# Two attentions that start from x before it is normalised, and joints without products of zeros on TensorE

**Profiler page.** How to read it: one execution, slowest core, us unless ns; L and a number is a source line. 1 busy time by engine, 2 the same in 40 slices (tenths; PEclk the granted TensorE clock), 3 DMA queues, 4 the chain that set the end, 5 groups by cost and what they waited for, 6 DMA issues and landing times.

```text
span 138.7 us, 2222 instructions; the slowest of 8 cores (129.1 to 138.7 us)
## 1 busy us (share of the span) xinstructions
PE 129.0 (93%) x824; PEld 92.6 (67%) x824; DVE 75.5 (54%) x207; ACT 74.9 (54%) x177; POOL 15.9 (11%) x31
## 2 busy tenths in 40 slices
PE   5979999789999988999999999899998999989993
PEld 2438874249975737785328986589984678469992
DVE  1587964984165555863497226384324676546311
ACT  3057956654404233943977870288474276268850
POOL 1184000000034034000000001100005300300000
PEclk9999999999999999988888888888888888888888
DMA  3999999999999992000000000000000000000001
GB/s 92 288 299 305 312 326 315 329 343 341 357 323 354 318 367 100 0 0 5 0 0 0 0 5 5 0 0 5 2 0 0 0 5 0 5 0 5 0 0 40
DMA packets 2029, 16.80 MB, mean 121 GB/s; under 512 B 224, under 2 KB 736, under 8 KB 992
## 3 DMA queue, kind: packets, MB, share of 16 engines
q1 hardware_dynamic: 1584, 13.73, 30.6%
q0 software_dynamic: 144, 2.62, 5.4%
q10 hardware_dynamic: 288, 0.26, 0.7%
HBM read 16.49 MB, written 0.13 MB: 120 GB/s over the span
## 4 chain that ended last, share of the span: by engine, by line
PE 66%; DMA 18%; ACT 5%; DVE 4%; issue 2%; POOL 2%; SPq 1%; POOLq 0%; DVEq 0%
DMA w_up<-in_w_up 18%; PE ps L596 13%; PE ps L466 8%; PE ps L347 6%; PE ps L495 6%; PE ps L502 6%; PE ps L646 3%; PE ps L428 3%; PE ps L631 3%; PE ps L358 2%; PE ps L362 2%; ACT disp_t L738 2%; PE ps L588 2%; PE ps L591 1%; PE ps L351 1%
## 5 line engine op out<-in xcount | busy, mean ns | idle before, releaser
L466 PE MATMUL ps<-w_up,slots_t 128*64 128x512 f32 x64 | 16.4, 653 | 0.7 <-DMA w_up<-in_w_up 0.7
L596 PE MATMUL ps<-act_hi,ffw_hi 128*128 128x256 f32 x64 | 13.2, 312 | 0.4 <-ACT act_hi L867 0.4
L362 PE MATMUL ps<-zeros 128*128 128x512 f32 x20 | 11.3, 715 | 1.5 <-DVE zeros L1023 1.5
L596 PE MATMUL ps<-act_lo,ffw_hi 128*128 128x256 f32 x64 | 12.6, 306 | 0.0
L596 PEld LDWEIGHTS ps<-act_hi,ffw_hi 128*128 128x128 f32 x64 | 10.9, 219 | 1.1 <-ACT act_hi L867 0.8
L466 PEld LDWEIGHTS ps<-w_up,slots_t 128*64 128x64 f32 x64 | 4.5, 145 | 9.7 <-issue 9.4
L596 PEld LDWEIGHTS ps<-act_lo,ffw_hi 128*128 128x128 f32 x64 | 10.8, 219 | 0.0
L1138 DVE TENSOR_TENSOR act_lo<-act_whole,act_hi 128x256 fp32r<-128x256 f32 x16 | 6.8, 424 | 6.4 <-ACT act_whole L882 5.6
L1064 DVE SCALAR_TENSOR_TENSOR gate_up<-ps,rz_s,w_up 128x512 f32<-128x512 f32 x8 | 6.0, 751 | 7.3 <-PE ps L466 7.0
L495 PE MATMUL ps<-w_down,hmid_t 128*64 128x128 f32 x128 | 8.6, 292 | 0.6 <-ACT hmid_t L808 0.6
L882 ACT ACTIVATE act_whole<-ps,late 128x256 f32<-128x256 f32 x16 | 7.1, 485 | 3.5 <-PE ps L596 3.5
(11 more groups left out here) (194 smaller groups left out, 245.7 us busy)
## 6 DMA issues: line engine op xcount, KB each, us to landing
w_up<-in_w_up SPq DMA_DIRECT2D x1, 3072.0 KB, 16.2
w_up<-in_w_up SPq DMA_DIRECT2D x2, 1536.0 KB, 22.6
ffw<-in_ffw SPq DMA_DIRECT2D x1, 2816.0 KB, 45.5
w_down<-in_w_down SPq DMA_DIRECT2D x2, 1280.0 KB, 29.3
ffw_hi<-in_ffw POOLq DMA_DIRECT2D x1, 2560.0 KB, 15.6
late<-in_late SPq DMA_DIRECT2D x1, 1186.0 KB, 33.6
disp<-in_slot_embeds SPq DMA_DIRECT2D x2, 256.0 KB, 5.0
first<-in_first ACTq DMA_DIRECT2D x1, 194.5 KB, 4.6
```

Of the source, the lines that this page charges most:

```text
L362: pe.matmul(ps[:, bank, :], zeros[:, 0:P], zeros[:], start=True, stop=True, skip_group_check=True)
L466: mm = pe.matmul(ps[e * SLOTS:e * SLOTS + SLOTS, 4 + t % HALF_T, :], slots_t[:, t * P + e * SLOTS:t * P + e * SLOTS + SLOTS], w_up[:, t, e ...
L596: return pe.matmul(ps[:, 4 * layer + o, 0:SEQ], w[:, at:at + P], view(part[:, layer, k, :]), start=k == 0 and part is act_hi, stop=k == HK ...
```

**Starting point.**

| what | before |
|---|---|
| median of 3 runs, us | 140.62 (140.15 to 140.78) |
| the profiled execution, its own time, us | 140.49 |
| its span on the slowest core (core 5), us | 138.7 |
| span of core 0 and of core 4, us | 129.1, 138.0 |
| mean granted clock of cores 0 to 3, 6 and 7 | 1.000 |
| mean granted clock of cores 4 and 5 | 0.891, 0.890 |
| TensorE busy on core 5, us | 129.0 |
| VectorE, ScalarE and GpSimd busy, us | 75.5, 74.9, 15.9 |
| share of TensorE in the chain that ended last | 66% |
| long products with zeros, passes and busy us (L362) | 20, 11.3 |
| short products with zeros, passes and busy us (L358) | 29, 8.1 |

**Task.**

```python
x = x + 0.5 * moe(ln(x))          # m0: soft mixture, 16 experts x 64 slots
x = x + linear_attention(ln(x))   # la: elu+1 features, 16 heads of 8
x = x + 0.5 * moe(ln(x))          # m1: the same weights as m0
x = x + 0.5 * ternary_ffn(ln(x))  # f0: hidden width 512
x = x + favor_attention(ln(x))    # fa: 32 positive random features a head
x = x + 0.5 * ternary_ffn(ln(x))  # f1: the same weights as f0

# linear attention (q, k, v from Wqkv)
q, k = elu(q) + 1, elu(k) + 1
out = (q @ (k.T @ v)) / (q @ k.sum(tokens) + 1e-6) @ Wproj.T + bproj
# favor attention, features of q and k
xw  = einsum("bhtd,hmd->bhtm", x, proj)
phi = exp(xw - max(xw)) * exp(-0.5 * sum(x * x)) + 1e-6
# mixture
dispatch, combine = softmax over tokens, softmax over slots
eout = (gelu(slots @ Wg + bg) * (slots @ Wu + bu)) @ Wd + bd
```

**Modification.** All counts of products with zeros behind the first stage's front become 0; the long ones at the start go from four to three, and those for tokens, rows and slots stay. Both attentions turn x itself as soon as it is there: VectorE builds `centre` (identity minus 1/128), TensorE multiplies with it the k and v weights of the first attention and the q, k and v weights of the second, ScalarE writes them back, and the deviation of a token is applied as a scale behind the product. Queries of the first attention still come from the normalised z. The biases of two up tiles come as rows of their own and are spread over the slots by two products; the weight loads are cut differently. The constant in the second attention's denominators is put in by a product, in place of a step of VectorE.

```diff
 DOWN_BIAS, DOWN = 4 * D, 5 * D
-UP_LOADS = ((0, 4), (4, 6), (6, 8))
-DOWN_LOADS = ((0, 4), (4, 8))
-LOADS = (("up", 0), ("up", 1), ("up", 2), ("down", 0), ("down", 1))
+UP_LOADS = ((0, 4), (4, 6), (6, 7), (7, 8))
+DOWN_LOADS = ((0, 2), (2, 4), (4, 8))
+SPREAD = (6, 7)
+SPREAD_ROWS = 2 * len(SPREAD)
+LOADS = (("up", 0), ("up", 1), ("up", 2), ("up", 3), ("down", 0), ("down", 1), ("down", 2))
 HEADS, HD = 16, 8
 FEAT = 32
 HF = HEADS * FEAT
...
 
 
-WARM = {"start": 4, "tokens": 4, "rows": 2, "slots": 2, "m0": 3, "la_sums": 2, "la": 4, "m1": 3, "f0": 4, "fa_sums": 2, "fa": 9}
+WARM = {"start": 3, "tokens": 4, "rows": 2, "slots": 2, "m0": 0, "la_sums": 0, "la": 0, "m1": 0, "f0": 0, "fa_sums": 0, "fa": 0}
...
-                sp.dma_start(dst[:, a:b, :].rearrange("p t n -> p (t n)"), ins[f"w_{part}{n}"]).then_inc(sem(f"ld_{part}{n}"), 16)
+                width = UP_BIAS if part == "up" and a in SPREAD else dst.shape[2]
+                sp.dma_start(dst[:, a:b, 0:width], ins[f"w_{part}{n}"].rearrange("p (t n) -> p t n", n=width)).then_inc(sem(f"ld_{part}{n}"), 16)
...
                 if st == "m0":
-                    pe.wait_ge(sem("zeros"), 1)
-                    keep_clock_long(0, WARM["start"])
+                    pe.wait_ge(sem("filled"), 1)
+                    keep_clock_long(7, WARM["start"])
+                    pe.wait_ge(sem("ld_bias"), 16)
+                    for j in range(len(SPREAD)):
+                        pe.matmul(ps[:, j, :], bias_rows[:, 2 * FE + j * P:2 * FE + j * P + P], bias_rows[:, 0:2 * FE], start=True, stop=True)\
+                            .then_inc(sem("bias_spread"), 1)
                     pe.wait_ge(sem("slot_var"), 1)
-                    keep_clock(0, WARM["tokens"])
+                    keep_clock(7, WARM["tokens"])
                     pe.wait_ge(*reached("m0_var", PER))
-                    keep_clock(0, WARM["rows"])
+                    keep_clock(7, WARM["rows"])
                     pe.wait_ge(sem("ld_first"), 16)
...
+                if st == "m0":
+                    pe.wait_ge(sem("ld_late"), 16)
+                    pe.wait_ge(sem("filled"), 3)
+                    pe.matmul(ps[:, 1, 0:2 * D], centre[:], lt("wqkv")[:, D:3 * D], start=True, stop=True).then_inc(sem("centred"), 1)
+                else:
+                    pe.matmul(ps[:, 3, 0:3 * D], centre[:], lt("fw")[:, 0:3 * D], start=True, stop=True).then_inc(sem("centred"), 1)
                 keep_clock_long(2, WARM[st])
 
...
@@ -534,21 +554,28 @@
 
                     pe.matmul(ps[:, QK_BANKS[k], :], lt("wqk_rows")[:, k * D:k * D + D], lt("proj_bd"), start=True, stop=True).then_inc(sem("qk_feat_ps"), 1)
 
-                turn_tokens(st, (0, 7))
-                pe.wait_ge(sem("ld_late"), 16)
-                wqkv = lt("wqkv")
-                for i in range(PER):
-                    pe.wait_ge(sem(f"{st}_zt"), i + 1)
-                    pe.matmul(ps[:, 2 + i, 0:D], la_zt[:, half(i)], wqkv[:, D:2 * D], start=True, stop=True).then_inc(sem(f"{st}_keys"), 1)
+                wqkv, fw = lt("wqkv"), lt("fw")
+                for i in range(PER):
+                    pe.wait_ge(sem("m0_x"), i + 1)
+                    turn(ps[:, 4 + i, 0:P], x[:, i, :]).then_inc(sem(f"{st}_xturned"), 1)
+                for k in range(2):
+                    mm = pe.matmul(ps[:, 6, half(k)], fw[:, k * D:k * D + D], centre[:], start=True, stop=True)
+                mm.then_inc(sem("centred"), 1)
+                for i in range(PER):
+                    pe.wait_ge(sem(f"{st}_xt"), i + 1)
+                    pe.matmul(ps[:, 2 + i, 0:D], la_xt[:, half(i)], wqkv[:, D:2 * D], start=True, stop=True).then_inc(sem(f"{st}_keys"), 1)
+                for i in range(PER):
+                    mm = pe.matmul(ps[:, 0, half(i)], la_xt[:, half(i)], wqkv[:, 2 * D:3 * D], start=True, stop=True)
+                mm.then_inc(sem(f"{st}_values"), 1)
+                turn_tokens(st, (4, 7))
+                pe.wait_ge(sem(f"{st}_zt"), PER)
                 pe.matmul(ps[:, 1, 0:SEQ], wqkv[:, 0:D], la_zt[:], start=True, stop=True).then_inc(sem(f"{st}_queries"), 1)
-                for i in range(PER):
-                    mm = pe.matmul(ps[:, 7, half(i)], la_zt[:, half(i)], wqkv[:, 2 * D:3 * D], start=True, stop=True)
-                mm.then_inc(sem(f"{st}_values"), 1)
-                pe.wait_ge(sem("den_rows"), 3)
-                for i in range(PER):
-                    pe.matmul(ps[:, 4 + i, 0:D + HEADS], den_rows[:, 0:P], den_rows[:, P:], start=True, stop=False, skip_group_check=True)
-                pe.wait_ge(sem(f"{st}_v"), 1)
-                pe.wait_ge(sem("la_ones"), 1)
+                pe.wait_ge(sem("pool_const"), 6)
+                for i in range(PER):
+                    pe.matmul(ps[:, 4 + i, 0:D + HEADS], den_rows[:, 0:P], den_rows[:, P:P + D + HEADS], start=True, stop=False, skip_group_check=True)
...
@@ -639,11 +667,11 @@
                 fw = lt("fw")
 
                 def transposed(k):
-                    pe.matmul(ps[:, 0, 0:SEQ], fw[:, k * D:k * D + D], fa_zt[:], start=True, stop=True).then_inc(sem(f"{st}_qk"), 1)
+                    pe.matmul(ps[:, 0, 0:SEQ], fw[:, k * D:k * D + D], fa_xt[:], start=True, stop=True).then_inc(sem(f"{st}_qk"), 1)
 
                 def features(a):
 
-                    pe.matmul(ps[:, 4 + a, :], fa_zt[:, half(a % 2)], qk_feat[:, a // 2, :], start=True, stop=True).then_inc(sem(f"{st}_xw"), 1)
+                    pe.matmul(ps[:, 4 + a, :], fa_xt[:, half(a % 2)], qk_feat[:, a // 2, :], start=True, stop=True).then_inc(sem(f"{st}_xw"), 1)
 
...
@@ -655,21 +683,23 @@
                                            lt("headcols"), start=True, stop=True)
                     mm.then_inc(sem(f"{st}_norms"), 1)
 
-                turn_tokens(st, (6, 7))
-                pe.wait_ge(sem(f"{st}_zt"), 1)
+                for i in range(PER):
+                    pe.wait_ge(sem("f0_x"), i + 1)
+                    turn(ps[:, 6 + i, 0:P], x[:, i, :]).then_inc(sem(f"{st}_xturned"), 1)
+                pe.wait_ge(sem(f"{st}_xt"), 1)
                 features(0)
-                pe.wait_ge(sem(f"{st}_zt"), PER)
+                pe.wait_ge(sem(f"{st}_xt"), PER)
                 transposed(0)
                 features(1)
                 norms(0)
                 features(2)
                 transposed(1)
-                for i in range(PER):
-                    mm = pe.matmul(ps[:, 1, half(i)], fa_zt[:, half(i)], fw[:, 2 * D:3 * D], start=True, stop=True)
-                mm.then_inc(sem(f"{st}_vrows"), 1)
                 features(3)
                 norms(1)
-                pe.wait_ge(sem("fa_const"), 2)
+                for i in range(PER):
...
@@ -688,6 +718,7 @@
                         mm = turn(ps[:, PHI_BANK[i][g // 2], half(g % 2)], fa_phi[:, PER + i, half(g)])
                         if g % 2:
...
@@ -695,7 +726,7 @@
                     for g in range(FG):
                         for r in range(2):
                             mm = pe.matmul(ps[r * 64:r * 64 + 64, 6 + i, g * VA:g * VA + VA], fa_phit[:, i, g, r * 64:r * 64 + 64], fa_kv[:, g, :],
-                                           start=True, stop=True)
+                                           start=False, stop=True, skip_group_check=True)
...
+                def bias_out(j):
+                    act.wait_ge(sem("bias_spread"), j + 1)
+                    act.copy(w_up[:, SPREAD[j], UP_BIAS:], ps[:, j, :]).then_inc(sem("up_bias"), 1)
+
                 if st == "m0":
+                    bias_out(0)
                     slot_norms(0)
+                    bias_out(1)
...
 
             def linear_attention_scalar(st):
-                for i in range(PER):
+                def key_exponentials(i):
+                    act.wait_ge(sem(f"{st}_keys"), i + 1)
+                    act.wait_ge(sem(f"{st}_rstd"), i + 1)
+                    act.activation(la_exp[:, 0, half(i)], ps[:, 2 + i, 0:D], ACT.Exp, scale=rstd[st][:, i:i + 1]).then_inc(sem(f"{st}_kexp"), 1)
+
+                def values(i):
+                    act.wait_ge(sem(f"{st}_values"), 1)
+                    act.mul(la_v[:, i, 0:D], ps[:, 0, half(i)], rstd[st][:, i:i + 1]).then_inc(sem(f"{st}_v"), 1)
+
+                def turned_out(i):
                     act.wait_ge(sem(f"{st}_zturned"), i + 1)
-                    act.copy(la_zt[:, half(i)], ps[:, 7 * i, 0:P]).then_inc(sem(f"{st}_zt"), 1)
-                for i in range(PER):
-                    act.wait_ge(sem(f"{st}_keys"), i + 1)
-                    act.activation(la_exp[:, 0, half(i)], ps[:, 2 + i, 0:D], ACT.Exp).then_inc(sem(f"{st}_kexp"), 1)
+                    act.copy(la_zt[:, half(i)], ps[:, 4 + 3 * i, 0:P]).then_inc(sem(f"{st}_zt"), 1)
+
+                act.wait_ge(sem("centred"), 1)
+                act.copy(lt("wqkv")[:, D:3 * D], ps[:, 1, 0:2 * D]).then_inc(sem("weights"), 1)
+                for i in range(PER):
+                    act.wait_ge(sem(f"{st}_xturned"), i + 1)
```

(154 more changed lines are left out.)

1 line of the change is left out of this document (added).

**Outcome.** Run time went down by 4.3%.

The recorded times of this job: 141.82 us median of 6 executions (134.48 to 144.23) after 140.49 (140.15 to 140.78); the ratio on record is 0.9566, interval 0.9538 to 0.9594, "faster". It can only be read with one thing known: all six executions of the kernel before had times that belong to cores at 0.81 of granted clock, as in the earlier trace rows, while the ratio takes from the changed kernel the two executions (134.48 and 134.75) in which no core fell to 0.81. Its other four, with two to four cores at 0.85 to 0.87 in the mean, took 141.78 to 144.23.

A forecast was written before the change was run, and what follows sets the result against it. It took TensorE to bound nearly the whole run (busy 129.0 of 138.7 us), with cores 4 and 5 at 0.81 setting the end; 140.6 - 4.0 + 4.7 = 141.3 us, range 134.5 to 147.5.

The forecast's parts named there:

- I assume that stays: End of the kernel: cores 4 and 5 set it, granted clock 0.81 from 66 us on, core 0 keeping 1.00.
- a lighter TensorE might keep those cores at full clock: Rival, cores 4 and 5: no 0.81, time near 132 us; no chance of its own, faster overall had 0.38.
- The gain, forecast as 4.0 us: Whole chain of core 0: early turns, zeros off the chain, shorter weight load and one divide less, together about 4 us.
- The front and first mixture: Weight load before gate and up, half a megabyte shorter against waits of 0.7 us there: 0.5 us gained.
- the early turn: Turning x itself: 1.4 us in the first attention, queries still waiting for z; 1.0 before the second.
- zeros that left the chain: Zeros behind the attention sums: 0.38 us in the first attention, the same taken in the second, 0.8 in all.
- a divide step less: One divide step removed: 0.3 us gained.
- The cost, forecast as 4.7 us: TensorE drops to 1.2 GHz at two or three joints of five: 3.4 to 5.1 us of climbs, 4.7 in the sum.
- 1.7 taken from the start of the kernel: One clock climb: the first eight passes of zeros took 6.43 us instead of 4.74, so about 1.7 us.
- The forecast's sign: Whole kernel: slower, at 0.50, against 0.38 faster and 0.12 within half a per cent.

**Why the forecast of 141.3 us and "slower" missed.**

**The main cause of the recorded ratio of 0.957 is the granted clock of the cores in that job, not the change.** The times of the kernel before there (140.15 to 140.78 us) are those of an execution whose profile had cores 4 and 5 at 0.81; two of six executions of the changed kernel escaped it (134.48 and 134.75), and the ratio compares those. In a job where most executions were free of it, the kernel before took 131.95 us and the seven free executions of the changed one 134.37 in the median, 1.8% more; the ratio on record for these executions is 1.0147 (1.0081 to 1.0213). Set like beside like, the change makes the kernel slower, by some 1.5 to 1.8%.

- **The step that failed: the end is set by "cores 4 and 5, whose granted clock is down at 0.81", and "I assume that stays".** It was taken for a property of the kernel because one page showed it. It was not: in later jobs the same kernel before had it in one of 29 executions. Where it did come to the changed kernel in the first job, in four of six executions, that took 141.78 to 144.23 us, close to the forecast of 141.3, though neither its gain nor its cost was of the size forecast. The forecast also named the rival that a lighter TensorE might keep those cores at full clock. The runs do not bear out its reason: with all zeros put back into the changed kernel, in a job where no kernel showed the 0.81, none of five executions had it, and without them three of ten did in another job. What brings the 0.81, and whether the change alters the odds at all, stays open; 2 free of 6 against 0 of 6 in one job and 7 free of 10 against 17 of 18 in another point opposite ways.
- **The gain, forecast as 4.0 us, was 1.3 on core 0.** The front and first mixture gave 0.92 there, 0.74 in the mean of the cores, against 0.5. The first attention gave 0.42 in all, where 1.4 was forecast for the early turn and 0.4 more for zeros that left the chain; taking the zeros out of the kernel before gave 0.17 of that by itself. Keys and values did pass the normalisation, but the queries did not, and their turn began 2.43 us behind the moments (39.03 to 41.46) instead of 2.29 (39.95 to 42.24), since VectorE does a step for the keys ahead of z. The forecast named the queries and yet priced the gain by the keys. The second attention gave nothing (14.41 instead of 14.37) where 1.0 was forecast for the early turn, 0.4 for zeros and 0.3 for a divide step less, though x was turned 0.31 us behind the last stage instead of 1.83. In the kernel before with its zeros taken out that stage took 14.03, so the rest of the change made it longer by 0.38. Two things that the forecast did not price stand on its chain: the product of the values moved behind the norms, so that ScalarE's scaling of them (0.63 us at 103.28) became a wait and the next turns began 9.7 us into the stage instead of 9.9; and the products that put in the constant, in place of the divide step, take 0.88 us of TensorE among those turns (0.44 at 106.42 and again at 107.45).
- **The cost, forecast as 4.7 us, was of the right kind.** TensorE did drop to half clock, for two or three stretches a core. A stretch cost 0.96 and 1.05 us at the feed-forward stages and 1.6 at the second mixture, against 1.7 taken from the start of the kernel; so 2.0 us on a core with two, and 3.7 on core 5 with three. Taking the same zeros out of the kernel before cost 6.7 us (138.79 against 132.05). The forecast's sign was therefore right where the clocks are equal, in part by luck: gain and loss were both too large.
- **Once the clock holds, the changed kernel is shorter, but hardly by its joints.** With zeros put back at three joints alone, the cores that kept the clock spanned 128.7 us in the median, those of the kernel before 129.6; the two attentions give 0.37 of that, the rest comes most likely with the front. The whole took 132.31, the same as before (ratio 1.0008, 0.9968 to 1.0047), since in each execution some core lost the clock once or twice and spanned 130.2 to 131.3. With all zeros put back it took 134.41 at full clock: zeros then held up turns of x that were ready, and the first attention, from the end of the mixture's products, took 11.3 us instead of 9.5.

The Trainium skill, page "TensorE: Matmul & The Clock Gate", section "HAM oscillation", tells of products that wait and then start at half rate again and again. The traces agree in kind: in the changed kernel it is two or three times in a run, 1.0 to 1.6 us each.

**What to carry to other kernels.**

Look at the granted clock of every core before reading a ratio: when one kernel's executions have a pair of cores at 0.81, compare undisturbed cores stage by stage, and run both again. Products that only keep TensorE busy are part of the schedule: when a joint is made shorter, they have to move behind the work that became ready earlier (2.58 us of them stood ahead of a turn of x here), and taking them out cost more (2.0 to 3.7 us a core) than the shorter path had won (1.3). Price a shortcut by its slowest operand, and price what it adds: early keys and values, with the edits beside them, gained 0.25 us in the first attention, where the queries ended last; in the second a scaling of the values and products for a constant stood on the chain, and the stage came out 0.38 longer than the old one without zeros.

**What the runs showed that was not expected.**

- Half clock came behind short pauses of TensorE: 2.10 us idle ahead of one drop on core 0 of the changed kernel, 1.58 us ahead of the other. The pause alone does not decide it: core 2 was idle for 2.05 us at the first of these joints in the same execution and kept 1.00. On core 0 of the kernel with zeros at three joints the clock fell inside the first attention, in whose 42 to 43 us TensorE was busy for 0.48 and had been busy for 0.88 to 1.00 of each microsecond before.
- Cores that run the same program drop at different joints in one execution: core 0 of the changed kernel in the two feed-forward stages, core 5 in the second mixture and the last stage. The slowest of eight is then worse than any one core's odds.
- The 0.81 came to pairs of cores: 4 and 5 in the profile before, with 6 and 7 of their die at 1.000; in other executions, going by their mean clocks of 0.80 to 0.87, to 0 and 1, 2 and 3, or 6 and 7 alone, once to 0 and 1 with 6 and 7, and only in two to both pairs of a die.
